# Small tables' rows by maxima over batched products, and another order of the start, in an 8-core recommendation kernel

**Profile.** How to read it: one execution, slowest core, us unless ns; L and a number is a source line. 1 busy time by engine, 2 the same in 40 slices (tenths; PEclk the granted TensorE clock), 3 DMA queues, 4 the chain that set the end, 5 groups by cost and what they waited for, 6 DMA issues and landing times.

```text
span 83.6 us, 1552 instructions; the slowest of 8 cores (81.9 to 83.6 us)
## 1 busy us (share of the span) xinstructions
PE 75.9 (91%) x597; PEld 67.1 (80%) x597; DVE 36.3 (43%) x84; ACT 30.4 (36%) x60; POOL 39.5 (47%) x58
## 2 busy tenths in 40 slices
PE   4999997079998999999999999999999799999980
PEld 1365992079677999999899989999997699999950
DVE  1583279584409808912880495079216120000010
ACT  3200060326325046742792476367415720001420
POOL 3498999899988998899899200000000000000000
PEclk9999999965579999999999999999999999999999
DMA  0789985182173128210399400000000000000000
GB/s 13 117 162 261 258 174 110 9 275 24 4 223 100 8 20 292 24 12 3 78 305 365 107 15 0 0 0 4 0 0 8 0 0 0 0 0 0 8 0 0
DMA packets 2313, 6.22 MB, mean 74 GB/s; under 512 B 1003, under 2 KB 1148, under 8 KB 2178
## 3 DMA queue, kind: packets, MB, share of 16 engines
q1 hardware_dynamic: 1446, 5.87, 24.9%
q0 software_dynamic: 832, 0.24, 4.1%
q10 hardware_dynamic: 28, 0.01, 0.0%
HBM read 6.09 MB, written 0.00 MB: 73 GB/s over the span
## 4 chain that ended last, share of the span: by engine, by line
PE 72%; DMA 9%; POOL 7%; ACT 3%; issue 3%; DVE 2%; DVEq 0%
PE b_l L553 31%; PE b_l L583 11%; PE b_g L566 7%; DMA xg<-in_table,idx 7%; POOL xg L294 6%; PE b_arr L538 5%; PE b_arr L472 3%; PE b_x L530 2%; DMA misc<-in_misc 2%; PE b_x L529 2%; PE b_g L503 2%; PE b_g L593 2%; PE b_l L503 1%; ACT g_sb L437 1%; PE b_x L544 1%
## 5 line engine op out<-in xcount | busy, mean ns | idle before, releaser
L294 POOL DMA_INDIRECT xg<-in_table,idx x26 | 32.2, 1239 | 6.4 <-issue 4.5
L553 PE MATMUL b_l<-w,prod 117*128 117x128 f32 (+1 forms) x224 | 30.8, 281 | 0.3 <-DVE prod L368 0.3
L553 PEld LDWEIGHTS b_l<-w,prod 117*128 117x128 f32 (+1 forms) x224 | 27.6, 191 | 1.5 <-issue 1.2
L368 DVE TENSOR_TENSOR prod<-arr,b_arr 117x384 f32<-117x384 f32 (+3 forms) x42 | 19.6, 504 | 20.8 <-ACT arr L425 18.2
L437 ACT ACTIVATE g_sb<-b_g 128x480 f32<-128x480 f32 (+1 forms) x11 | 9.8, 985 | 3.9 <-PE b_g L566 3.9
L425 ACT ACTIVATE arr<-b_arr 117x384 f32<-117x384 f32 (+1 forms) x18 | 7.8, 454 | 8.2 <-PE b_arr L538 7.5
L538 PE MATMUL b_arr<-x_parts,sels 128*117 128x384 f32 (+1 forms) x30 | 9.7, 385 | 0.0
L583 PE MATMUL b_l<-g_sb,w 128*128 128x128 f32 x78 | 9.0, 276 | 0.0
L583 PEld LDWEIGHTS b_l<-g_sb,w 128*128 128x128 f32 x78 | 8.8, 192 | 0.1
L472 PE MATMUL b_x<-warm 128*128 128x512 bf16 x12 | 5.5, 630 | 1.2 <-DVE warm L300 1.2
L566 PE MATMUL b_g<-xd,h_t 64*128 64x160 f32 x64 | 6.0, 315 | 0.6 <-ACT h_t L432 0.4
(11 more groups left out here) (78 smaller groups left out, 71.9 us busy)
## 6 DMA issues: line engine op xcount, KB each, us to landing
w<-in_w SPq DMA_DIRECT2D x3, 640.0 KB
wt<-in_wt SPq DMA_DIRECT2D x1, 1026.0 KB
w_raw<-in_w SPq DMA_DIRECT2D x1, 819.0 KB
w<-in_w SPq DMA_DIRECT2D x1, 576.0 KB
small<-in_small SPq DMA_DIRECT2D x1, 544.0 KB, 7.9
small<-in_small SPq DMA_DIRECT2D x1, 480.0 KB, 6.0
xg<-in_table,idx POOLq DMA_INDIRECT x26, 4.5
sels_raw<-in_sels SPq DMA_DIRECT2D x1, 298.2 KB, 8.4
```

What stands on the lines that cost most here:

```text
L294: pool.indirect_dma_start(xg[:, j, :], None, table, bass.IndirectOffsetOnAxis(ap=idx[0:KG, j:j + 1], axis=0)).then_inc(s_gather[p], 16)
L368: dve.tensor_tensor(prod[0:K, at % PROD_RING, 0:N], arr[p % 2][i][0:K, 0:N], b_arr[(ARRS * p + j) % BANKS][0:K, 0:N], ALU.mult).then_inc(s ...
L553: m = pe.matmul(b_l1[p % 2][:, g * H:(g + 1) * H], prod[0:K, at % PROD_RING, g * P:(g + 1) * P], w0[0:K, n * H:(n + 1) * H], start=(n == 0 ...
```

**Timings so far.**

| what | us |
|---|---|
| median of 3 runs | 85.48 (85.23 to 85.81) |
| the profiled execution's own time | 85.47 |
| span of its slowest core | 83.6 |
| TensorE busy | 75.9 (91%) |
| VectorE busy | 36.3 (43%) |
| ScalarE busy | 30.4 (36%) |
| GpSimd busy | 39.5 (47%) |

**Computes.**

```python
e = stack([tbl_f[ids[:, f]] for f in range(39)], axis=1)   # (1024, 39, 16) float32
# tables: 125000 or 12500 rows (25 of them), 1250 (8) or 1000 (6) rows
x0 = h = e
for W in (W0, W1):                                          # (128, 39*39), (128, 39*128)
    h = einsum('bfd,bqd,hfq->bhd', x0, h, W.reshape(128, 39, -1))
    outs.append(h)
z = sum(concatenate(outs, axis=1), axis=2)                  # (1024, 256)
h = concatenate([z, dense_ctx], axis=1)
h = maximum(h @ W_top1 + b_top1, 0)
h = maximum(h @ W_top2 + b_top2, 0)
y = h @ W_top3
```

**Modification.**

- Small tables: the one-hot of all high parts (128 columns in all) is transposed on TensorE; a bf16 matmul of it with a constant matrix puts -2^127 into every candidate of another high part, the look-up accumulates onto it in the same PSUM bank, and VectorE takes the maximum straight from PSUM. The mask, its product and the masked tiles are gone. The split into two parts goes bank by bank, and the transposes are 8 instead of 16.
- Constants (identity and the matrix of 2^127, bf16) come in the first load, 94 KB instead of 30; the selections are cast by GpSimd, behind the fifth gather, instead of by ScalarE.
- The columns of the first phase's 24 samples are copied first; those of the other 104 within the first phase, three copies on ScalarE and one on VectorE.
- W0 comes in two parts: two products' first, the other five when the first five gathers have landed; W1's pieces wait for one batch of gathers more.
- No memset behind the first ten gathers, and 100 instead of 160 columns behind the others. Unused matmuls: 6, 1, 5, 3, and one before each of the last two stages.

```diff
@@ -40,8 +40,15 @@
 LOW_ROWS = P
 W1_PIECES = 4
-WARM = (6, 6, 6, 5)
-SPACE = 160
+WARM = (6, 1, 5, 3, 1, 1)
+SPACE = 100
+
+FIRST = 2
+
+CAST_BEHIND = 4
+
+
+FAR = 2.0 ** 127
 def pairs_of(nf):
...
@@ -184,8 +193,9 @@
         x_t_out = b_x[:, 0:GMAX * XF].rearrange("p (g f) -> p g f", f=XF)
         b_bc = b_l1 + b_g
-        b_small = b_arr + [b_x, b_l1[0]]
-        b_str = [b_l1[1], b_g[0], b_g[1], b_arr[0]]
+        b_small = b_arr + b_l1
+        b_hi = b_x
+        b_str = b_g
         b_z, b_m1, b_m2, b_y = b_l1[NPH % 2], b_arr + [b_x], b_g, b_l1[(NPH - 1) % 2]
...
@@ -260,21 +273,26 @@
             dst = g_sb[:, :, b0:b0 + nb].rearrange("q f (g s c) -> q g s c f", s=2, c=HALF_B)[:, :, s]
             return dst, b_g[s][:, 0:G * HALF_N].rearrange("q (g c f) -> q g c f", c=HALF_B, f=XF)
-        def small_x(k):
-            return (x_parts[SMALL_HIGH:P, :].rearrange("r (b d) -> r d b", d=D)[:, k * DQ:(k + 1) * DQ, :],
-                    b_str[k][SMALL_HIGH:P, :].rearrange("r (d b) -> r d b", d=DQ))
+        def small_x(j, e, first):
+
+            b0, b1 = (0, plan[0][1]) if first else (plan[0][1], NB)
+            d0 = j * DH + e
+            return (x_parts[SMALL_HIGH:P, :].rearrange("r (b d) -> r d b", d=D)[:, d0:(j + 1) * DH:2, b0:b1],
+                    b_str[j][64 * e:64 * e + 64, :].rearrange("r (d b) -> r d b", d=DQ)[:, :, b0:b1])
         @block.sync
         def _(sp):
             sp.dma_start(misc[:, :], misc_in).then_inc(s_ids, 16)
-            for i, c, c1 in ((0, 0, HALF_COL), (1, HALF_COL, SCOLS)):
+            for i, (c, c1) in enumerate(zip(SMALL_CUTS, SMALL_CUTS[1:])):
                 sp.dma_start(small[:, c:c1], small_in[:, c:c1]).then_inc(s_small_in[i], 16)
             sp.dma_start(sels_raw[:, :], sels_in).then_inc(s_sel_in, 16)
-            sp.dma_start(w0_raw[:, :, :], w0_in).then_inc(s_w0, 16)
+            sp.dma_start(w0_raw[:, :, 0:FIRST * H], w0_in[:, :, 0:FIRST * H]).then_inc(s_w0a, 16)
+            sp.wait_ge(s_gather[0], 16 * plan[0][3])
+            sp.dma_start(w0_raw[:, :, FIRST * H:], w0_in[:, :, FIRST * H:]).then_inc(s_w0b, 16)
             f0 = 0
             for p in range(W1_PIECES):
-                sp.wait_ge(s_gather[p], 16 * plan[p][3])
+                sp.wait_ge(s_gather[p + 1], 16 * plan[p + 1][3])
                 f1 = NF * (p + 1) // W1_PIECES
                 sp.dma_start(w1[:, f0:f1, :], w1_in[:, f0:f1, :]).then_inc(s_w1, 16)
                 f0 = f1
...
@@ -286,61 +304,66 @@
         @block.gpsimd
         def _(pool):
-            pool.memset(es[:, :, :], 0.0).then_inc(s_es0, 1)
-            pool.memset(es_parts[:, 0, :].bitcast(F32), 0.0).then_inc(s_es0, 1)
+            pool.memset(lo_bf[:, :], 0.0).then_inc(s_lo0, 1)
+            pool.memset(es_parts[:, :, :].bitcast(F32), 0.0).then_inc(s_es0, 1)
             pool.wait_ge(s_idx, 1)
             for p, (b0, nb, j0, jn) in enumerate(plan):
                 for j in range(j0, j0 + jn):
                     pool.indirect_dma_start(xg[:, j, :], None, table,
                                             bass.IndirectOffsetOnAxis(ap=idx[0:KG, j:j + 1], axis=0)).then_inc(s_gather[p], 16)
-                    pool.memset(spacer[:, j, :], 0.0)
+                    if p >= 2:
+                        pool.memset(spacer[:, j, :], 0.0)
+                    if j == CAST_BEHIND:
+                        pool.wait_ge(s_sel_in, 16)
+                        raw = sels_raw[:, :].bitcast(BF16)
+                        pool.tensor_copy(sels[:, 0:PICKS], raw[:, 0:PICKS]).then_inc(s_pick, 1)
+                        pool.tensor_copy(sels[:, PICKS:], raw[:, PICKS:]).then_inc(s_sel, 1)
         @block.vector
         def _(dve):
             dve.memset(warm[:, :], 0.0).then_inc(s_warm, 1)
             dve.wait_ge(s_ids, 16)
             dve.tensor_tensor(idx[:, :], idx_raw, first_row.broadcast_to([P, GATHERS]), ALU.add).then_inc(s_idx, 1)
-            dve.tensor_scalar(ident_bf[:, :], number[0:SMALL, :], row_no[0:SMALL, :], None, ALU.is_equal).then_inc(s_idbf, 1)
             dve.wait_ge(s_idf, 16)
             dve.tensor_scalar(lo_i[:, :], ids_f[:, :], P - 1, None, ALU.bitwise_and).then_inc(s_lo, 1)
             dve.tensor_scalar(hi_i[:, :], ids_b, 7, None, ALU.logical_shift_right).then_inc(s_hi, 1)
             dve.wait_ge(s_lo, 1)
-            dve.tensor_copy(lo_bf[:, :], lo_i[:, :]).then_inc(s_lo, 1)
+            dve.wait_ge(s_lo0, 1)
+            dve.tensor_copy(lo_bf[0:SMALL, :], lo_i[:, :]).then_inc(s_lo, 1)
             dve.wait_ge(s_hi, 1)
             dve.tensor_copy(hi_f[:, :], hi_i[:, :]).then_inc(s_hi, 1)
             dve.wait_ge(s_hi, 2)
-            dve.tensor_tensor(hi_mask[:, :, :], hi_f[:, :].unsqueeze(2).broadcast_to([P, SMALL, NHI]),
-                              number[:, 0:NHI].unsqueeze(1).broadcast_to([P, SMALL, NHI]), ALU.is_equal).then_inc(s_hi, 1)
+            f, c = 0, 0
+            for nh in sorted(set(highs)):
+                n = highs.count(nh)
+                dve.tensor_tensor(hi_hot[:, c:c + n * nh].rearrange("b (f h) -> b f h", h=nh), hi_f[:, f:f + n].unsqueeze(2).broadcast_to([P, n, nh]),
+                                  number[:, 0:nh].unsqueeze(1).broadcast_to([P, n, nh]), ALU.is_equal).then_inc(s_hi, 1)
+                f, c = f + n, c + n * nh
             for k in range(NBC):
                 dve.wait_ge(s_bc, k + 1)
                 f0, f1 = k * BC, min(SMALL, (k + 1) * BC)
                 dve.tensor_scalar(onehot[:, f0:f1, :], b_bc[k][:, 0:(f1 - f0) * NB].rearrange("p (f b) -> p f b", b=NB),
                                   row_no, None, ALU.is_equal).then_inc(s_oh, 1)
-            def mask_rows(k):
+            def take_rows(k):
                 f, n, nh, c = banks[k]
                 dve.wait_ge(s_rows, k + 1)
-                if k == 0:
-                    dve.wait_ge(s_hi, 3)
-                dve.tensor_tensor(masked[k][:, :, :, :], b_small[k][:, 0:n * D * nh].rearrange("p (f d h) -> p f d h", d=D, h=nh),
-                                  hi_mask[:, f:f + n, 0:nh].unsqueeze(2).broadcast_to([P, n, D, nh]), ALU.mult).then_inc(s_masked, 1)
-
-            def sum_rows(k):
+                dve.tensor_reduce(es[:, :, f:f + n].rearrange("p d f -> p f d"),
+                                  b_small[k][:, 0:n * D * nh].rearrange("p (f d h) -> p f d h", d=D, h=nh), AX.X, ALU.max).then_inc(s_es, 1)
+
+            def small_low(k):
                 f, n, nh, c = banks[k]
-                dve.wait_ge(s_masked, k + 1)
-                if k == 0:
-                    dve.wait_ge(s_es0, 1)
-                dve.tensor_reduce(es[:, :, f:f + n].rearrange("p d f -> p f d"), masked[k][:, :, :, :], AX.X, ALU.add).then_inc(s_es, 1)
-
-            mask_rows(0)
+                dve.wait_ge(s_eshi, k + 1)
+                dve.tensor_tensor(es_parts[:, :, 32 + f:32 + f + n], es[:, :, f:f + n], es_parts[:, :, f:f + n].bitcast(F32),
+                                  ALU.subtract).then_inc(s_eslo, 1)
+
+            take_rows(0)
             for k in range(1, NSB):
-                mask_rows(k)
-                sum_rows(k - 1)
-            sum_rows(NSB - 1)
-            dve.wait_ge(s_eshi, 1)
-            dve.tensor_tensor(es_parts[:, 1:, 32:64], es[:, :, :], es_parts[:, 1:, 0:32].bitcast(F32), ALU.subtract).then_inc(s_eslo, 1)
+                take_rows(k)
+                small_low(k - 1)
+            small_low(NSB - 1)
             def split_low(p):
                 j0, jn = plan[p][2:]
...
@@ -376,15 +396,24 @@
                 dve.tensor_tensor(xd[p % 2][:, 0:G, :, 0:NF], x_t_out[:, 0:G, 0:NF].unsqueeze(2).broadcast_to([P, G, HALF_B, NF]),
                                   mask.unsqueeze(1).unsqueeze(3).broadcast_to([P, G, HALF_B, NF]), ALU.mult).then_inc(s_xd, 1)
-            for k in (1, 3):
-                dve.wait_ge(s_str, k + 1)
-                dve.tensor_copy(*small_x(k)).then_inc(s_sxv, 1)
+            split_low(0)
+            dve.wait_ge(s_str, 2)
+            for e in range(2):
+                dve.tensor_copy(*small_x(1, e, True)).then_inc(s_sxv, 1)
+            c = FIRST * H
+            dve.wait_ge(s_w0a, 16)
+            dve.tensor_tensor(w0[:, 0:c], w0_raw[:, 0, 0:c], w0_raw[:, 1, 0:c], ALU.add).then_inc(s_w0r, 1)
             dve.wait_ge(s_ones, 2)
             for p in range(NPH):
                 for n in range(3):
                     multiply(p, n)
+                    if p == 0 and n == 0:
+                        dve.wait_ge(s_w0b, 16)
+                        dve.tensor_tensor(w0[:, c:], w0_raw[:, 0, c:], w0_raw[:, 1, c:], ALU.add).then_inc(s_w0r, 1)
                 spread_x(p)
                 multiply(p, 3)
+                if p == 0:
+                    dve.tensor_copy(*small_x(1, 1, False)).then_inc(s_sxv, 1)
                 multiply(p, 4)
                 if p + 1 < NPH:
                     split_low(p + 1)
...
@@ -400,10 +429,10 @@
         @block.scalar
         def _(act):
             act.dma_start(ids_f[:, :], idf_in).then_inc(s_idf, 16)
```

(141 more changed lines are left out.)

**Estimate beforehand.** The prediction took the kernel to be bound, where the change acts, by the start, with TensorE mostly without a gap from its first arrangement at 23.49 us; 85.5 - 7 + 2.3 = 80.8 us, range 79.2 to 83.2.

**Effect.** Change in run time: -3.8%.

| | before | changed |
|---|---|---|
| median, us | 85.36 (85.14 to 85.81, 4 runs) | 82.81 (81.61 to 84.3, 4 runs) |
| ratio, 95% interval | | 0.9624 [0.9532, 0.9716] |
| the profiled execution's time, and span of its slowest core | 85.47, 83.6 | 82.68, 80.6 |

A forecast was written before the change was run, and what follows sets the result against it.

The forecast's parts named there:

- 7 us earlier: Start of the kernel: with the small tables' chain shorter and gathers sooner, x is picked and copied near 16.5 us.
- Given back: about 1.5 us in the first phase.: First phase: three copies now sit on ScalarE and VectorE waits for W0's second part, costing about 1.5 us.
- a case for the other side: First phase: W0's rest and second gathers land after 26 us, 8 us stretch, halved clock, 86.5 us; slower by over 1%: 0.03.
- The 2.3 us: Whole kernel: the amount added back to the time after the 7 us saved at the start.
- the sum: Whole kernel: 85.5 - 7 + 2.3 = 80.8 us.
- The second batch lands near 23 us and caps the gain at about 5 us.: Second gathers: two casts on GpSimd stand before the sixth gather, so landing near 23 us limits the gain to about 5 us.

**Why the prediction was right in its sum, and what it missed.**

The prediction was 80.8 us, range 79.2 to 83.2, and faster; it came to 82.81 us, a ratio of 0.9624 [0.9532, 0.9716].

**The main cause.** The kernel is faster because TensorE's first arrangement (its first matmul that reads x_parts) starts 7.9 us earlier, at 15.2 instead of 23.1 us on the mean of the eight cores. Of the 7.9 us, 5.1 are left at the first pick of the second phase, 4.3 in the mean span (78.7 instead of 83.0 us) and 3.0 in the span of the slowest core (80.6 instead of 83.6 us), which sets the time. Part of what was won is the clock: in the kernel before, TensorE idled from 14.1 to 17.2 us and ran the next 6.3 us at 0.50 of its clock. Filling that idle time of the old kernel with 16 more unused matmuls, and changing nothing else, gave 82.52 us and 0.9654 [0.9588, 0.972], as much as the whole change. With the changed kernel's own gaps filled too and the old pauses between the gathers, the time was 81.49 us and 0.9518 [0.9473, 0.9563]. So at equal clock and equal pauses the rest of the change is worth about 1.4% of the time before, some 1.2 us. That rest is the shorter chain of the small tables, the copies of 24 samples first, W0 in two loads and the constants. Of these, two were taken back alone: with the masks back the transposes started 1.4 us later, and with W0's second part asked for at the start the time was 82.9 us, as in the changed kernel.

**"7 us earlier" at the start.** Right, with two of its reasons of another size. The last split of the small tables' rows into two parts was forecast near 14.3 us and ended at 12.91. The pauses between the first five gathers were taken for 0.43 us each; without them the pitch only went from 1.65 to 1.48 us, since 0.27 us passes between two issues without a memset, and with all pauses back the first arrangement still started at 15.2 us on the mean. What brought the fifth gather forward is its landing: 2.8 us after issue instead of 5.56 on the cores profiled. The held-back load of W0 helps there: with its second part asked for at the start again, the first gathers were split at 13.8 to 15.4 us instead of 12.1 to 12.7.

**"Given back: about 1.5 us in the first phase."** Right in kind, too small in size: from the first arrangement to the first pick of the second phase it took 7.6 us on the mean, against 4.8 before, so 2.8 us were given back. The wait for W0's second part was seen; that the idle time it leaves would halve the clock behind it on five of the eight cores was in the prediction only as a case for the other side. Cores 1 and 5 paid for it with 79.9 and 80.2 us; with the gaps filled by unused matmuls seven cores took 77.5 to 78.4 us. The 2.3 us that the sum subtracts from the gain are more than the 1.5 us, and the prediction does not say how they are made up.

**"The second batch lands near 23 us and caps the gain at about 5 us."** The second gathers had landed at 20.7 to 21.7 us, and the earliest first pick of the second phase came at 21.8 us, where it was 27.9 us on the mean before: a cap of about 6 us, by these two numbers. On three cores TensorE waited 0.8 us for the split of the second gathers, on the other five next to nothing. The cap was not where most of the time went.

**What the sum left out: the slowest of eight cores.** It reckons one chain of work. The mean span's gain of 4.3 us comes near the 4.7 us of the sum, in part by luck: 0.9 us more was won at the start than forecast and 1.3 us more was given back. But the sum treated the dropped pauses on GpSimd (no memset behind the first ten gathers, shorter ones behind the rest) as gain alone, and they made TensorE's signals come late on one core: ScalarE started its copy of x 1.2 to 1.9 us after the last pick of the second to fourth phases instead of 0.27 us, and this core took 80.6 us at a full clock where the best took 77.2. The old kernel with its clock held, 82.52 us with all cores within 2 us, went to 85.0 to 89.67 us once it had the new pauses; the changed kernel with its gaps filled took 82.09 to 87.2 us, and 81.16 to 81.62 us on another chip once it had the old ones. That is why the profiled execution took 82.68 us where its best cores' spans would have allowed about 79.3 us (77.2 us and the 2.1 us by which time and span differ there).

Still open: by what mechanism the closer issue of gathers delays TensorE's signals, which part of the new pauses does it, and why it falls on single cores.

**What to carry to other kernels.**

Read the spans of all cores before the slowest one's page: a change that brings the median core from 83.1 to 78.4 us brought the time down by 2.6 here. Before a chain is shortened, fill the idle time ahead of it with unused matmuls and measure that alone; it cost one constant here and gave the same. Where someone put a pause between gathers, take it out by itself and look at every core and several runs.

**What the runs showed that was not expected.**

- The memsets between GpSimd's gathers do work that no row shows. With a pitch of 1.60 us instead of 1.65 and none of the first ten pauses, TensorE's signals came late on one core: number 3 in the changed kernel and, with core 1 beside it, in the old kernel with the new pauses, and number 7 in two variants of the changed kernel (with its gaps filled, and with the masks back). These two ran on one chip, the old kernel with the new pauses on another. In the changed kernel the copy of x that waits for them was 1.2 to 1.9 us behind the last pick, and that only while gathers were being issued: the last late copy started at 41.9 us, the last gather's issue ended at 44.9 us, and the next copy was on time. The waits show it as "remote", or as TensorE's own, with the granted clock at 1.00 in the profile of the changed kernel.
- Idle time in the first phase halved TensorE's clock on some cores and not on others: of eight cores of one execution two had a mean clock of 0.957, three 0.978 and three 1.000. Gaps of 1.02 and 1.34 us left it at 1.00, one of 1.22 us and four of 1.63 to 2.27 us did not.
